# A spline blend moved from matmuls to elementwise chains

### What is the reference?

```python
def spline_reconstruct(control_points, out_size, in_size):
    n = out_size * in_size
    idx, f = _catmull_rom_grid(control_points.shape[0], n)
    p0, p1, p2, p3 = (control_points[idx[0]], control_points[idx[1]],
                      control_points[idx[2]], control_points[idx[3]])
    f2 = f * f
    f3 = f2 * f
    w = 0.5 * (2.0 * p1 + (p2 - p0) * f
               + (2.0 * p0 - 5.0 * p1 + 4.0 * p2 - p3) * f2
               + (3.0 * p1 - p0 - 3.0 * p2 + p3) * f3)
    return w.reshape(out_size, in_size)
...
x = x + retention(layernorm(x))
h = layernorm(x)
return x + (silu(h @ gate_w.T) * (h @ up_w.T)) @ down_w.T
```

### What was edited?

The shift of the coefficient planes, the table of powers, the transposes and the matmuls of the blend are removed. Three tables with the fraction f and its square and cube for every weight (f32 in memory, 1024 columns of each for a supertile) are loaded with a cast to f16 on GpSimd's queue, double-buffered. For each matrix, parts 0 and 1 are evaluated on VectorE and part 2 on GpSimd, each as a chain of six tensor operations over 1024 columns. The coefficients are read as broadcast operands. Then two predicated copies over 1024 columns pick the part, SBUF to SBUF. The scratch slabs lie in a part of `AB` that was not in use at that time; the wait before the last stage names them too.

```diff
-    FT = sbuf("FT", [128, 2560], F16)
+    FT = sbuf("FT", [128, 6144], F16)
-    WRK = sbuf("WRK", [128, 1536], F32)
+    WRK = sbuf("WRK", [128, 1024], F32)
...
-    PHI = WRK[:, 1024:1536]
-    LB = [FT[0:36, 0:128], FT[0:36, 128:256]]
-    JR36 = [FT[0:36, 256 + 768 * k:256 + 768 * (k + 1)] for k in range(3)]
+    BSL = AB[:, 18432:19456]
+    CSL = [AB[:, 19456:20480], AB[:, 20480:21504]]
+    TMPV = AB[:, 21504:22528]
+    TMPP = AB[:, 22528:23552]
...
-    for mi in range(3):
-        for part in range(3):
...
-            B.op("vector", lambda e, a3=pl[3]: e.tensor_mul(tmp1, a3, PHI),
-                 "sv", w=("t1",), r=("phi", ptk[3]))
...
-                B.op("tensor", lambda e, p=pj, l=lb,
-                     jr=JR36[mi][:, 0:512]:
-                     e.matmul(p[:, 0:512], l, jr, start=True, stop=True),
-                     "st", w=(pjt,), r=(btok, "JR"))
...
-                B.op("vector", lambda e, p=pj, mk=mkj:
-                     e.copy_predicated(out=p[:, 0:256], mask=mk,
-                                       data=p[:, 256:512]),
-                     "sv", w=(pjt,), r=(pjt, "mk"))
...
+        B.war("gpsimd", f"fb1{bi}", f"fb2{bi}", f"fb3{bi}")
+        dma("gpsimd", "sF0" if bi == 0 else "sF1", t3(f1b), f1f[s],
+            w=(f"fb1{bi}",))
...
+        B.war("gpsimd", "mk")
+        dma("gpsimd", "sMK", t3(mkb), mkf[s], w=("mk",))
+        dma("gpsimd", "sMK", t3(mkc), mkcf[s], w=("mk",))
...
         for m in range(3):
...
+            def bc(part, q, mi=mi):
+                dq = mi * 12 + part * 4 + q
+                return (APLr[:, 4 * s:4 * s + 4, dq:dq + 1]
+                        .broadcast_to([128, 4, 256]), f"apl{dq}")
+
+            def chain(eng, sem, slab, stok, tmp, ttok, part):
+                s3 = t3(slab); tm3 = t3(tmp)
...
+                B.op(eng, lambda e: e.tensor_tensor(out=s3, in0=fv[0], in1=b1,
+                                                    op=ALU.mult),
+                     sem, w=(stok,), r=(ftk[0], k1))
...
+                B.op(eng, lambda e: e.tensor_tensor(out=s3, in0=s3, in1=b0,
+                                                    op=ALU.add),
+                     sem, w=(stok,), r=(stok, k0))
...
+                B.op(eng, lambda e: e.tensor_tensor(out=tm3, in0=fv[1], in1=b2,
+                                                    op=ALU.mult),
+                     sem, w=(ttok,), r=(ftk[1], k2))
+                B.op(eng, lambda e: e.tensor_tensor(out=slab, in0=slab, in1=tmp,
+                                                    op=ALU.add),
+                     sem, w=(stok,), r=(stok, ttok))
...
+                B.op(eng, lambda e: e.tensor_tensor(out=tm3, in0=fv[2], in1=b3,
+                                                    op=ALU.mult),
+                     sem, w=(ttok,), r=(ftk[2], k3))
+                B.op(eng, lambda e: e.tensor_tensor(out=slab, in0=slab, in1=tmp,
+                                                    op=ALU.add),
+                     sem, w=(stok,), r=(stok, ttok))
+
+            chain("gpsimd", "sp", csl, ctok, TMPP, "tp", 2)
+            chain("vector", "sv", gsl, gtok, TMPV, "tv", 0)
+            chain("vector", "sv", BSL, "bsl", TMPV, "tv", 1)
...
+            B.op("vector", lambda e, o=gsl: e.copy_predicated(out=o, mask=mkb,
+                                                              data=BSL),
+                 "sv", w=(gtok,), r=(gtok, "bsl", "mk"))
+            B.rd("vector", ctok)
+            B.op("vector", lambda e, o=gsl, d=csl:
+                 e.copy_predicated(out=o, mask=mkc, data=d),
+                 "sv", w=(gtok,), r=(gtok, ctok, "mk"))
...
-        B.war("sync", *(ABTOK + XYTOK + APTOK))
+        B.war("sync", *(ABTOK + XYTOK + APTOK +
+                        ("bsl", "csl0", "csl1", "tv", "tp")))
```

More of the change, by code:

```diff
@@ L316, in build_nc @@
                                  "sv", w=wtok, r=("XF0", ptok))
[L318 to L321, removed]
-    for mi in range(3):
-        dma("gpsimd", "sF0", JR36[mi][12 * mi:12 * mi + 12, :], jrtt,
-            w=("JR",), r=("JR",))
-    for mi in range(3):
-        for part in range(3):
[L327 to L331, removed]
-            B.op("vector", lambda e, a3=pl[3]: e.tensor_mul(tmp1, a3, PHI),
-                 "sv", w=("t1",), r=("phi", ptk[3]))
[L334 to L358, removed]
     _wsem = ("sWB0", "sWB1", "sWB2c", "sWB3")
@@ L389, in flat4 @@
         return t.rearrange("(s tj p j) -> s p tj j", tj=4, p=128, j=256)
+    f1f = flat4(f1t); f2f = flat4(f2t); f3f = flat4(f3t)
     mkf = flat4(mskt)
@@ L399, in blend_supertile @@
         bi = s % 2
+        f1b = FT[:, bi * 1024:bi * 1024 + 1024]
+        f2b = FT[:, 2048 + bi * 1024:2048 + bi * 1024 + 1024]
+        f3b = FT[:, 4096 + bi * 1024:4096 + bi * 1024 + 1024]
         mkb = MKT[:, 0:1024]
         mkc = MKT[:, 1024:2048]
-        fv = lambda b, tj: b.rearrange("p (tj j) -> p tj j", j=256)[:, tj, :]
-        B.war("gpsimd", "mk")
[L404 to L434, removed]
-                B.op("tensor", lambda e, p=pj, l=lb,
-                     jr=JR36[mi][:, 0:512]:
-                     e.matmul(p[:, 0:512], l, jr, start=True, stop=True),
-                     "st", w=(pjt,), r=(btok, "JR"))
[L439 to L444, removed]
-                B.op("vector", lambda e, p=pj, mk=mkj:
-                     e.copy_predicated(out=p[:, 0:256], mask=mk,
-                                       data=p[:, 256:512]),
-                     "sv", w=(pjt,), r=(pjt, "mk"))
[L449 to L457, removed]
@@ new lines, in blend_supertile @@
+        t3 = lambda b: b.rearrange("p (c j) -> p c j", j=256)
+        B.war("gpsimd", f"fb1{bi}", f"fb2{bi}", f"fb3{bi}")
+        dma("gpsimd", "sF0" if bi == 0 else "sF1", t3(f1b), f1f[s],
+            w=(f"fb1{bi}",))
+        dma("gpsimd", "sF0" if bi == 0 else "sF1", t3(f2b), f2f[s],
+            w=(f"fb2{bi}",))
+        dma("gpsimd", "sF0" if bi == 0 else "sF1", t3(f3b), f3f[s],
+            w=(f"fb3{bi}",))
+        B.war("gpsimd", "mk")
+        dma("gpsimd", "sMK", t3(mkb), mkf[s], w=("mk",))
@@ L458, in blend_supertile @@
+        dma("gpsimd", "sMK", t3(mkc), mkcf[s], w=("mk",))
+        fv = (t3(f1b), t3(f2b), t3(f3b))
+        ftk = (f"fb1{bi}", f"fb2{bi}", f"fb3{bi}")
         for m in range(3):
+            mi = gmi[m]
             slot = (bi if m == 0 else (2 + bi if m == 1 else 1 - bi))
-            gtoks = tuple(f"gs{slot}_{tj}" for tj in range(4))
-            B.rd("sync", *gtoks)
-            gs = GST[:, slot * 1024:slot * 1024 + 1024]
+            gsl = GST[:, slot * 1024:(slot + 1) * 1024]
+            gtok = f"gs{slot}"
+            cpar = _blu["u"] % 2; _blu["u"] += 1
+            csl = CSL[cpar]; ctok = f"csl{cpar}"
+            def bc(part, q, mi=mi):
[4 more added lines that the diff above has]
+                s3 = t3(slab); tm3 = t3(tmp)
+                b1, k1 = bc(part, 1); b0, k0 = bc(part, 0)
+                b2, k2 = bc(part, 2); b3, k3 = bc(part, 3)
+                B.rd(eng, ftk[0], k1)
+                B.war(eng, stok)
+                B.op(eng, lambda e: e.tensor_tensor(out=s3, in0=fv[0], in1=b1,
+                                                    op=ALU.mult),
+                     sem, w=(stok,), r=(ftk[0], k1))
+                B.rd(eng, k0)
+                B.op(eng, lambda e: e.tensor_tensor(out=s3, in0=s3, in1=b0,
+                                                    op=ALU.add),
+                     sem, w=(stok,), r=(stok, k0))
+                B.rd(eng, ftk[1], k2)
+                B.war(eng, ttok)
+                B.op(eng, lambda e: e.tensor_tensor(out=tm3, in0=fv[1], in1=b2,
[4 more added lines that the diff above has]
+                     sem, w=(stok,), r=(stok, ttok))
+                B.rd(eng, ftk[2], k3)
+                B.war(eng, ttok)
+                B.op(eng, lambda e: e.tensor_tensor(out=tm3, in0=fv[2], in1=b3,
[7 more added lines that the diff above has]
+            chain("vector", "sv", BSL, "bsl", TMPV, "tv", 1)
+            B.rd("vector", "bsl", "mk", gtok)
+            B.war("vector", gtok)
+            B.op("vector", lambda e, o=gsl: e.copy_predicated(out=o, mask=mkb,
[5 more added lines that the diff above has]
+                 "sv", w=(gtok,), r=(gtok, ctok, "mk"))
+            B.rd("sync", gtok)
@@ L463, in blend_supertile @@
             c = dma("sync", "sqG" if s % 2 == 0 else "sqG1", gfl[m][s],
-                    gs.rearrange("p (tj j) -> p tj j", j=256),
-                    r=gtoks, w=(f"G{m}",) + gtoks)
+                    t3(gsl), r=(gtok,), w=(f"G{m}", gtok))
             gw_cnt[m][s] = c
```

### Where does the old version spend its time?

One profiled execution on the slowest core, in us unless ns is written; L12 is line 12 of the kernel. 1 busy time (PEld: TensorE's weight loads), 2 busy tenths in 40 slices (PEclk: granted clock), 3 DMA queues, 4 the chain that ended last, 5 costly groups with the idle time before them and its releaser, 6 DMA issues.

```text
span 12122.4 us, 73304 instructions; the slowest of 8 cores (12013.1 to 12122.4 us)
## 1 busy us (share of the span) xinstructions
PE 5466.3 (45%) x20706; PEld 2108.7 (17%) x20706; DVE 2481.4 (20%) x4777; ACT 1263.6 (10%) x2991; POOL 446.7 (4%) x663
## 2 busy tenths in 40 slices
PE   0212102225343352525253431538997666566566
PEld 0000000001111110101011110213443222222222
DVE  6310104413232231313131024022111110000000
ACT  0101002101111110101011010011111110000000
POOL 0001001000000000000000000000000000000000
PEclk9998555555555555555556765759998887778788
DMA  1744332221212212121212211322223333423332
GB/s 34 94 95 117 87 98 79 71 71 44 67 50 58 60 43 73 45 73 42 75 42 61 60 61 61 104 83 60 57 58 81 83 80 82 124 69 71 110 73 64
DMA packets 1572072, 866.45 MB, mean 71 GB/s; under 512 B 1229247, under 2 KB 1431268, under 8 KB 1562468
## 3 DMA queue, kind: packets, MB, share of 16 engines
q1 hardware_dynamic: 1227012, 584.78, 18.2%
q0 software_dynamic: 37472, 142.70, 5.3%
q10 hardware_dynamic: 307200, 134.27, 4.4%
HBM read 433.79 MB, written 360.71 MB: 66 GB/s over the span
## 4 chain that ended last, share of the span: by engine, by line
DMA 40%; PE 37%; DVE 12%; issue 6%; ACT 4%; ACTq 0%; SPq 0%; DVEq 0%; POOL 0%; POOLq 0%
PE pW L721 8%; PE pW L989 8%; PE pW L915 6%; PE pW L918 6%; PE pA L437 6%; DMA BNC<-g_dn 4%; DVE pA L451 4%; DMA ARENA<-g_dnT 4%; DMA BNC<-g_gate 3%; DMA BNC<-g_up 3%; DMA MKT<-mskt 3%; DMA g_dnT<-BNC 2%; DMA g_gateT<-BNC 2%; DMA g_upT<-BNC 2%; PE pQc L441 2%
## 5 line engine op out<-in xcount | busy, mean ns | idle before, releaser
L915 PE MATMUL pW<-AB,ARENA 128*128 128x512 f16 x4096 | 1610.8, 393 | 593.8 <-DVE EVC L936 442.9
L721 PE MATMUL pW<-AB,ARENA 128*128 128x512 f16 x4096 | 1043.5, 420 | 1535.7 <-DMA ARENA<-wv_bT 534.7
L437 PE MATMUL pA<-FT 36*128 36x512 f16 x1536 | 891.9, 582 | 1824.4 <-ACT FT L421 1767.3
L918 PE MATMUL pW<-AB,ARENA 128*128 128x512 f16 x4096 | 1608.7, 393 | 0.0
L446 DVE COPY_PREDICATED pA<-MKT,pA 128x256 f32<-128x256 uint8 x1536 | 655.5, 427 | 3649.9 <-PE pA L437 1859.7
L989 PE MATMUL pW<-AB,ARENA 128*128 128x512 f16 x4096 | 977.6, 405 | 589.7 <-DMA ARENA<-g_dnT 589.7
L441 PE MATMUL pQc<-FT 36*128 36x256 f16 x1536 | 578.6, 377 | 1091.9 <-DVE pA L451 1057.3
L456 ACT CAST GST<-pA 128x256 f16<-128x256 f32 x1536 | 571.8, 373 | 3145.1 <-DVE pA L451 2475.5
L721 PEld LDWEIGHTS pW<-AB,ARENA 128*128 128x128 f16 x4096 | 410.6, 106 | 2101.2 <-issue 1738.2
L451 DVE COPY_PREDICATED pA<-MKT,pQc 128x256 f32<-128x256 uint8 x1536 | 659.8, 430 | 295.3 <-PE pQc L441 186.3
L989 PEld LDWEIGHTS pW<-AB,ARENA 128*128 128x128 f16 x4096 | 419.1, 103 | 1148.3 <-issue 766.4
(11 more groups left out here) (95 smaller groups left out, 2201.5 us busy)
## 6 DMA issues: line engine op xcount, KB each, us to landing
ARENA<-g_dnT SPq DMA_DIRECT2D x32, 2048.0 KB, 13.8
g_dn<-GST SPq DMA_DIRECT2D x128, 256.0 KB, 2.3
g_gate<-GST SPq DMA_DIRECT2D x128, 256.0 KB, 2.3
g_up<-GST SPq DMA_DIRECT2D x128, 256.0 KB, 2.5
g_gateT<-BNC SPq DMA_DIRECT2D x128, 256.0 KB, 2.0
g_upT<-BNC SPq DMA_DIRECT2D x128, 256.0 KB, 2.0
XFT<-xT SPq DMA_DIRECT2D x32, 1024.0 KB, 5.0
ARENA<-g_gateT SPq DMA_DIRECT2D x64, 512.0 KB, 4.6
```

The lines of the kernel that those rows point to most:

```text
L437: e.matmul(p[:, 0:512], l, jr, start=True, stop=True),
L721: s0=st0, s1=sp0: e.matmul(p[:], wt, i, start=s0, stop=s1))
L915: e.matmul(p[:], l, i, start=s0, stop=s1)
L918: e.matmul(p[:], l, i, start=s0, stop=s1)
```

### How fast was the old version?

| what | value |
|---|---|
| time, median of 2 runs | 12362.19 us (12287.73 to 12436.64) |
| the profiled execution's own time | 12123.98 us |
| its span (slowest core, core 3) | 12122.4 us |
| spans of the eight cores | 12013.1 to 12122.4 us |
| VectorE busy | 2481.4 us (20%) |
| TensorE busy | 5466.3 us (45%) |
| ScalarE busy | 1263.6 us (10%) |
| GpSimd busy | 446.7 us (4%) |
| VectorE busy on lines 332 to 356 (shift of the planes) | 125.1 us |
| one head, 4221 to 4407 us | 186 us, VectorE busy 65.05 us of it |

### What was expected?

The prediction took VectorE and GpSimd working in turns in the blend as the bound: 0.25 ms start, 128 x 85 us = 10.9 ms, 1.2 ms normalisation, scans, transposes, 5.5 ms afterwards: 17.9 ms, put at 17,300 us, range 13,900 to 18,900 us.

### Faster or slower?

The kernel now needs 47.2% more time.

The changed kernel takes 17890.4 us (median of 11 runs, 17756.59 to 18135.99 us). The kernel before took 12346.91 us beside it (10 runs). The ratio is 1.472, with a 95% interval of 1.4621 to 1.4819: slower by 47%. The profiled execution has a span of 17840.1 us. In some executions the cores of one die (cores 0 to 3, or 4 to 7) show a lower granted clock and take some per cent longer; where all runs of a kernel had that, the cores of its other die are compared.

What follows compares the result with a forecast made beforehand.

Steps and rivals of the forecast that it cites:

- The step that VectorE needs 45 us for a supertile: Blend stage: six VectorE chains take 38 us and the predicated copies 7 us, together 45 us for each supertile.
- The step that the engines take turns: Blend stage: VectorE's two-SBUF-input operations contend with GpSimd's SBUF reads, so a supertile takes 85 us.
- two sums: Whole kernel: 17.9 ms if VectorE and GpSimd take turns in the blend, 13.2 to 13.8 ms if they overlap.
- the likelier case: Blend stage: VectorE and GpSimd work in turns, 85 us for each supertile, 10.9 ms for 128.
- engines that overlap: Blend stage: VectorE and GpSimd work at once, VectorE sets 45 to 50 us per supertile; kernel 13.2 to 13.8 ms.
- The way to a faster kernel: Blend: broadcast operands at packed rate (36 x 0.69 + 7 = 32 us), GpSimd overlapping; near 11,900 us; faster by over 2%: 0.03.
- A supertile in turns: Blend stage: VectorE's 45 us plus GpSimd's 40 us, 85 us for each of 128 supertiles.
- Normalisation, scans and transposes: Beside the blend operations: about 1.2 ms, with the transposes stopping the stores for nearly 0.2 ms eight times.
- the full sum: Whole kernel in turns: start, 128 supertiles, normalisation with scans and transposes, and the unchanged end, 17.9 ms.
- the last one: Whole kernel: the time was put a little under the full sum of 17.9 ms, at 17,300 us.

### Why was the prediction right, and where it missed?

The change takes a spline blend from TensorE, ScalarE and VectorE working in PSUM and makes it 42 VectorE and 18 GpSimd operations of 1024 columns for each of 128 supertiles. The kernel went from 12347 to 17890 us. The forecast was 17,300 us with a range of 13,900 to 18,900 us.

**The main cause.** VectorE and GpSimd take turns. Alone, a chain's operations take 1.22 or 0.69 us on VectorE; beside GpSimd's chain the same ones mostly take 2.2 to 3.1 us (the longest 3.65 us). With GpSimd's chain left out the kernel took 14709 us, 3.2 ms less than 17890 us: of the 5.5 ms lost, more than half. With that chain put on VectorE, 18 operations more for it in each supertile, it took 16497 us, still 1.4 ms less than with GpSimd's help.

**The other cause** is VectorE's own work. Without any GpSimd chain the kernel is still 2.3 ms above the 12410 us that the kernel before took beside it. Six chains of 6.6 us and six copies of 1.33 us, gaps between the operations included, are some 48 us for each supertile, as much as the 48.5 us that a supertile took on average before with weight sweeps, hand-overs and transposes all included. The normalisations, the scans and above all the transposes, behind which the stores stop, come on top: an operation that needs its output buffer back waited for stores and loads for 1755 us in that kernel. What it gives back that TensorE's weight sweeps now lie beside VectorE's work, no run measured by itself.

**The step that VectorE needs 45 us for a supertile held.** It rested on 692 ns for 512 f32 columns and 1225 ns for 2048 packed f16 columns. The trace has 1.22 us for 1024 columns with a broadcast coefficient, 0.69 us packed and 1.23 us for the copy: 45 us of busy time. The gaps between the 42 operations, some 3 us more, were not in it. With a packed tile for the coefficient these operations took 0.69 us too. The Trainium skill, "VectorE: DVE Perf Modes", section "What auto-detection actually checks", ties the doubled rate of a two-input operation to 16-bit tensors with step 1 or -1. By that rule the broadcast operand loses it; the trace agrees with 1.22 against 0.69 us.

**The step that the engines take turns held, as a choice between two sums.** Nothing in the trace before showed it; it was marked as the likelier case. It sets the time: for engines that overlap, the forecast was 13.2 to 13.8 ms. (That sum was added up wrong: with 45 to 50 us for a supertile its own terms give 12.7 to 13.4 ms.) The runs narrowed the step. With memsets in place of GpSimd's chain, GpSimd was busy for 5537 us, the kernel took 14763 us, and VectorE's blend operations stayed at 1.22 and 0.69 us; with as many copies that read one SBUF operand it took 18955 us. A VectorE sum over one SBUF operand took 2.29 us beside a GpSimd cast, as alone. So it is GpSimd's reads, against VectorE's operations with two SBUF inputs, the predicated copies among them. The Trainium skill, "SBUF — State Buffer", section "Who interferes with whom", says the same: a VectorE instruction with two SBUF inputs contends with a GpSimd instruction that reads SBUF and not with one that only writes it. The trace agrees in both halves. The way to a faster kernel, broadcast operands at the packed rate and engines that overlap, failed at both conditions.

**The terms that were mis-sized.** A supertile in turns was put at 85 us, the plain sum of 45 and 40 us; it took 80.5 us. That the two lie so close is partly luck. VectorE was busy for 72.3 us of it, so GpSimd's chain held it up for 27 us and not for 40 us: 23 of the 42 VectorE operations ran when the chain was done. The other 8 us, 5 us of waits, nearly all for stores, and 3 us of gaps between operations, were not in the sum. GpSimd's 18 operations take about 35 us and not 40 when nothing holds them up (1.90 us with a broadcast operand, 2.11 us without). Normalisation, scans and transposes were put at 1.2 ms; the stage's 11961 us less 128 x 80.5 us leave 1.7 ms. The two errors, 0.6 ms too much and 0.5 ms too little, cancel in the full sum of 17.9 ms (its terms as written give 17.8 ms). VectorE's own work was put too low: with the engines overlapped the forecast stayed under 13.8 ms, and the kernel without GpSimd's chain took 14709 us.

**The step that failed** is the last one: the time was put at 17,300 us, "a little under the full sum", with no row behind it. I had hedged between two cases by shifting the number. The mechanism is either there or not; the full sum of the likelier case was 17.9 ms, and 17.89 ms was measured, with the help of the errors that cancel.

### What carries over to other kernels?

GpSimd is no free helper for a VectorE that works on two SBUF inputs: its 18 operations for each supertile would take 128 x 35.5 us = 4.5 ms by themselves, and they made VectorE busy for 3.45 ms more. They were cheaper on VectorE itself (16497 against 17890 us). To see it, compare the duration of one instruction in a stretch where GpSimd is busy with the same instruction where it is idle; the waits don't show it. When moving work off matmuls, price it per unit on the engine that gets it (here 10.3 us became 48 us on VectorE), and set that against the whole time of the unit, not against that engine's low share of busy time.

### What did the runs show of the hardware?

- The turns are not always fair. Against GpSimd's two-input operations VectorE got about one for one (17 operations beside GpSimd's 18 in one supertile). Against back-to-back copies of 1024 f16 columns, 28 of which took 27.6 us, 81 VectorE operations that take 0.69 to 1.23 us alone lasted 27.5 to 29.2 us each.
- Memsets of 1024 f16 columns on GpSimd took 0.97 us each, and a two-input VectorE operation beside them 1.22 us, as alone. But a VectorE `tensor_scalar` of 256 f32 columns that takes 0.73 us alone lasted 24.85 us beside 28 of them.
- A VectorE sum over one SBUF operand of 2048 f32 columns took 2.29 us beside a GpSimd cast, as alone.
- The turns also reached operations that the change didn't touch: two-input f32 subtractions of 512 columns in a normalisation took 1769 ns on average instead of 692 ns.
- A VectorE operation that waits its turn counts as busy. VectorE showed 10209 us busy with GpSimd's chain and 6759 us without it, for the same number of instructions, 6990.
